# Three bf16 matmuls on a constant in each visit of the interaction loop, and 24 ahead of it

### What does this kernel compute?

```python
def _L3_gnn_ref(x, f_ij, idx_i, idx_j, rcut_ij, W_in, b_in, W_f, b_f, W_out, b_out):
    h = x @ W_in.T + b_in
    Wij = shifted_softplus(f_ij @ W_f.T + b_f) * rcut_ij[:, None]
    x_ij = h[idx_j] * Wij
    agg = jax.ops.segment_sum(x_ij, idx_i, num_segments=n_atoms)
    return shifted_softplus(agg @ W_out.T + b_out)
```

### What was edited?

`one16` is the 104x128 bf16 matrix of ones that the kernel already holds. `keep_clock` multiplies it with itself, repeated to 512 columns, into a bank of PSUM. It runs 24 times into bank 2 ahead of the loop, and three times in each `product`, into the bank that the product of that visit then overwrites. In `product` the wait for the bank to be read out (`s_sp`) now comes ahead of the wait for the attributes (`s_at`), with the three matmuls between them.

```diff
             ins.then_inc(s_count, 1)
+            def keep_clock(bank, times):
+                for _ in range(times):
+                    eng.matmul(ps[0:EW, bank, 0:512], one16, one16.unsqueeze(1).to_broadcast([TP, 4, EW]),
+                               start=True, stop=True)
+
             eng.wait_ge(s_h, NGR)
+            keep_clock(2, 24)
             eng.wait_ge(s_tab, 1)
             eng.wait_ge(s_load, 32 * PAIR)
...
             def product(v):
+                if v >= DEPTH:
+                    eng.wait_ge(s_sp, v - DEPTH + 1)
+                keep_clock(2 + v % DEPTH, 3)
                 eng.wait_ge(s_at, v + 1)
-                if v >= DEPTH:
-                    eng.wait_ge(s_sp, v - DEPTH + 1)
                 eng.matmul(PROD[v % DEPTH], attr_t[v % DEPTH], w_f, start=True, stop=True).then_inc(s_prod, 1)
```

More of the change, by code:

```diff
@@ L1862, in product @@
             def product(v):
-                eng.wait_ge(s_at, v + 1)
                 if v >= DEPTH:
                     eng.wait_ge(s_sp, v - DEPTH + 1)
+                keep_clock(2 + v % DEPTH, 3)
+                eng.wait_ge(s_at, v + 1)
                 eng.matmul(PROD[v % DEPTH], attr_t[v % DEPTH], w_f, start=True, stop=True).then_inc(s_prod, 1)
```

### What does the profiler show before the change?

The page is one execution under the profiler, slowest core; times in us unless marked ns, Lnnn a source line. Parts: engine busy times, 40 slices in busy tenths (PEclk is TensorE's granted clock), DMA queues, the critical chain, the costliest instruction groups (busy, mean ns, idle before and its releaser), DMA issues. The chain is left out here.

```text
span 3515.8 us, 49218 instructions
## 1 busy us (share of the span) xinstructions
PE 2558.9 (73%) x9732; PEld 1567.9 (45%) x9733; DVE 1705.8 (49%) x5128; ACT 862.7 (25%) x2011; POOL 1356.8 (39%) x1326
## 2 busy tenths in 40 slices
PE   3677788875666666677778777877685687878777
PEld 1233444445566666644334333433344344444444
DVE  7999222234454555534136414631473455555555
ACT  1333122231111111101001300120012444445443
POOL 2000000005555555523770476057701555555551
PEclk9999877765555555558989889988897555555556
DMA  0000000023233333321110011011103111111110
GB/s 7 3 0 0 20 0 0 0 45 90 79 85 84 82 84 84 84 67 26 17 17 1 12 17 14 1 12 17 16 1 110 44 45 45 45 44 46 43 45 32
DMA packets 198946, 129.02 MB, mean 37 GB/s; under 512 B 137259, under 2 KB 182107, under 8 KB 197746
## 3 DMA queue, kind: packets, MB, share of 16 engines
q0 software_dynamic: 40224, 60.17, 7.8%
q1 hardware_dynamic: 152745, 59.97, 6.8%
q10 hardware_dynamic: 5803, 7.08, 0.7%
HBM read 107.59 MB, written 13.34 MB: 34 GB/s over the span
## 5 line engine op out<-in xcount | busy, mean ns | idle before, releaser
L1532 PE MATMUL ps<-adj,small 125*128 (+1 forms) x3150 | 681.6, 374 | 5.4 <-issue 5.1
L1257 POOL DMA_INDIRECT edge_rows<-pay,small x425 | 513.8, 1209 | 129.2 <-issue 129.2
L1706 POOL DMA_INDIRECT adj<-h_rows,adj x416 | 397.7, 956 | 354.7 <-DVE adj L1771 211.9
L924 POOL DMA_INDIRECT work<-p_rows,small x416 | 397.1, 955 | 347.6 <-DVE work L1002 186.1
L1532 PEld LDWEIGHTS ps<-adj,small 125*128 125x128 bf16 x3150 | 323.6, 103 | 315.9 <-issue 78.6
L1877 PE MATMUL ps<-adj 128*128 128x125 f32 x928 | 279.1, 454 | 165.7 <-DVE work L1781 149.1
L1081 PE MATMUL ps<-work 128*128 x1024 | 303.7, 452 | 103.3 <-DVE work L983 66.6
L1092 PE MATMUL ps<-small,work 128*128 128x64 f32 x1024 | 252.8, 402 | 167.6 <-issue 167.6
L1877 PEld LDWEIGHTS ps<-adj 128*128 128x128 f32 x928 | 214.9, 322 | 319.6 <-issue 296.8
L1092 PEld LDWEIGHTS ps<-small,work 128*128 128x128 f32 x1024 | 243.5, 327 | 185.5 <-issue 184.6
L1081 PEld LDWEIGHTS ps<-work 128*128 128x128 f32 x1024 | 239.3, 323 | 118.3 <-issue 113.4
(11 more groups left out here) (309 smaller groups left out, 3321.9 us busy)
## 6 DMA issues: line engine op xcount, KB each, us to landing
work<-dst_all SPq DMA_DIRECT2D x256, 64.0 KB
work<-edge_attr SPq DMA_DIRECT2D x256, 64.0 KB
edge_rows<-pay,small POOLq DMA_INDIRECT x425
work<-p_rows,small POOLq DMA_INDIRECT x416
adj<-h_rows,adj POOLq DMA_INDIRECT x416
adj<-adj SPq DMA_DIRECT2D x232, 24.0 KB
pay<-edge_pay SPq DMA_DIRECT2D x106, 46.9 KB
work<-x_kept SPq DMA_DIRECT2D x2, 1562.5 KB, 6.5
```

The lines of the kernel that those rows point to most:

```text
L924: eng.indirect_dma_start(gathered[:, at:at + D], None, p_rows[:, :], bass.IndirectOffsetOnAxis(ap=src_i[:, c:c + 1], axis=0)).then_inc(s_g ...
L1257: eng.indirect_dma_start(edge_rows[:, :], bass.IndirectOffsetOnAxis(ap=place[:, k:k + 1], axis=0), pay[:, k * ROW:(k + 1) * ROW], None).th ...
L1532: ins = eng.matmul(ps[:, j, 0:cw], parts[k][:, i * D:(i + 1) * D], cols, start=first and i == 0, stop=last and i == 2, skip_group_check=True)
L1706: eng.indirect_dma_start(gathered[:, at:at + D], None, h_rows[:, :], bass.IndirectOffsetOnAxis(ap=row3_i[:, c, DST_C:DST_C + 1], axis=0)). ...
```

### What were the times without the change?

| | |
|---|---|
| time, median of 3 runs (lowest, highest) | 3540.99 us (3540.72, 3548.55) |
| profiled execution, its own time | 3517.52 us |
| its span | 3515.8 us |
| TensorE matmuls busy | 2558.9 us, 73% of the span |
| VectorE busy | 1705.8 us, 49% |
| GpSimd busy | 1356.8 us, 39% |
| ScalarE busy | 862.7 us, 25% |
| mean granted TensorE clock | 0.708 |

### What was predicted before the run?

The prediction took TensorE to set the pace at 2.51 us where the loop flows; a raised clock would leave about 2.3 us, saving 0.21 us x 232 = 49 us, giving 3492 us, between 3425 and 3620.

### Faster or slower?

The edit cost 3.6% of the run time.

The changed kernel takes 3670.61 us (median of 8 runs, 3664.37 to 3675.01), the kernel before 3540.86 us. The ratio is 1.0363 (95% interval 1.0351 to 1.0374): 130 us slower. The profiled execution took 3676.09 us, its span 3674.3 us.

The account below looks back on a forecast made before the run.

Parts of the forecast that it names:

- the fillers: Three added 16-bit matmuls per visit raise the clock most of the time, falling back in some stalls; 0.6 us at full clock.
- the fp32 passes: TensorE's fp32 matmul work in the loop, said to leave the clock at 0.50 though busy 79.64 of 100 us.
- The fp32 work of a visit: TensorE's own work per loop visit, predicted to fall from 2.51 to roughly 1.6 us at a raised clock.
- VectorE and GpSimd then hold the pace at about 2.3 us: In the loop at the raised clock, these engines set the pace, saving 0.21 us x 232 = 49 us.
- the pauses: Stalls in the loop, 0.73 us of about 3.24 us per visit, which a faster TensorE does not remove.
- the way to the other side: Loop clock stays near 0.50 or keeps falling back: 3.7 us a visit, 107 us more, 3648 us; slower had chance 0.29.
- The range: Predicted time of the whole changed kernel: between 3425 and 3620 us around 3492 us.
- The 24 ahead lie mostly under a wait: The matmuls before the loop cost up to 10 us, mostly under the wait for the table of visits.

### Why was the prediction wrong?

The main cause of the 130 us: the three matmuls ran at the lower clock, 1.2 GHz, and made TensorE the one engine that sets the pace of the loop. At that level they add 3 x 0.427 = 1.28 us to the 2.51 us that TensorE's own work of a visit takes, 3.79 us in all, and TensorE was busy for 100.00 of every 100 us from 2800 to 3600 us. The loop had taken 3.24 us a visit, and now took 3.78 us, by the time that GpSimd's gathers span. The difference over 232 visits is 0.54 x 232 = 125 us. With the three taken out of the loop alone, and the 24 ahead and the new order of waits left in, the time was that of before (ratio 0.9987, 0.9953 to 1.0022).

- **The added matmuls ("the fillers") raise the clock most of the time.** This is the step that failed, and it turned the sign. The 24 ahead of the loop raised it (the granted clock was 1.00 for some us, and the first transpose took 0.27 us), but it fell within the first visits and the granted clock was 0.50 over the rest of the loop. With six matmuls in each visit it moved between 0.50 and 1.00, with nine it was at 1.00. The prediction had taken the kind of operand for the reason, the fp32 passes. They do not hold the clock down by themselves: with nine it was 1.00 beside the same fp32 work, and with product and sum cut to 16-bit operands and the three kept it was still 0.50 to 0.55. Why three in each visit leave it at 0.50 stays open.
- **The fp32 work of a visit falls from 2.51 to roughly 1.6 us at the full clock.** In kind right, and it is even less: 1.38 us, by the run with nine.
- **VectorE and GpSimd then hold the pace at about 2.3 us between the pauses, and 49 us are saved.** Too much, and this would have failed even at the full clock. With TensorE's work cut far below what a full clock could do (28 of 100 us busy) the kernel took only 20.9 us less than before, 0.6%. The prediction took the gain in flow as won in every visit and the pauses as fixed at 0.73 us a visit. With TensorE that free, VectorE's messages did flow at 2.21 us, but a visit still took 3.18 us by the gathers: the pauses grew to 0.97 us, and most of the faster flow was lost again. One part of VectorE's pauses can be seen in the trace of the kernel before: it loads the table entries of eight visits at a time into registers, 29 loads with a median of 1.84 us. Why the other pauses come was not tried and stays open.
- **If the clock stays low, a visit takes 3.7 us with the pauses absorbed, 107 us more, 3648 us.** This was the way to the other side, and it is what happened, the mechanism included: TensorE no longer pauses, and VectorE's idle time ahead of the message that the trace puts down to no wait fell from 142.4 to 10.8 us. Only the price was low: the three were taken at 1.2 us, from a row of mixed matmuls, and cost 1.28 us.
- **The range.** It ended at 3620 us, below the 3648 us that the prediction itself worked out for the way to the other side, while it gave a slower kernel a chance of 0.29. A range with such a case in mind had to reach over it.
- **The 24 ahead lie mostly under a wait.** Held: TensorE had waited 12.26 us for the first attributes ahead of the loop; the 24 took 8.45 us, and it still waited 2.87 us after them. With the loop's three taken out and the 24 left in, the kernel was no slower than before.

The Trainium skill, "TensorE: Matmul & The Clock Gate", section "Why this matters for your kernels", advises to keep TensorE busy without a break to reach the full clock. By that rule the changed loop, without an idle stretch from 2800 to 3600 us, would have run at 1.00; the measurement differs and decides: 100.00 of 100 us busy by the profile, clock 0.50. In the run with six in each visit the clock went from 1.00 to 0.50 around 5 us in which TensorE was busy for 3.15, with pauses of 0.82 and 1.03 us. The section "HAM oscillation — how this bites in real kernels" of the same page of the Trainium skill tells of matmuls that lose the clock in every wait between bursts, there waits for a DMA that are longer than the bursts. The run with six agrees in that the clock fell at pauses; these were shorter than one visit's work, which took 2.68 us at the full clock.

### What carries over to other kernels?

Before paying for a clock, find out what it could win: make the engine's work much lighter in a trial kernel and see whether the loop shortens. Here that gave 0.6%, so no number of matmuls on a constant could have been worth much, and the best that was run (one in each visit, ratio 1.0003) was merely free. Here extra work cost nothing as long as the engine's own visit stayed below the loop's (one in each visit), and what went over it was paid in full (three). So price it at the lower clock, and look at the clock in the trace after adding it.

### What did the runs show of the hardware that was not expected?

- TensorE busy for 100.00 of 100 us, in 800 us on end, with the clock at 0.50, with three bf16 matmuls in each visit beside the fp32 product, sum and transpose.
- More extra work ran in less time: 130 us over the kernel before with three, 88 us with six, 61 us with nine (one run) in each visit. The same visit with six took 5.07 us at one level of the clock and 2.68 us at the other.
- Once raised by nine in each visit, the clock held at 1.00 from 2800 to 3400 us, through windows with 94.84 to 100.00 of 100 us busy, fp32 work included.
- VectorE's idle time ahead of the message was 214.6 us with TensorE busy for 80% of the loop and 210.8 us with TensorE busy for 28%.
- In a loop that is fully unrolled, VectorE still stopped 29 times for a load of registers, with a median of 1.84 us.
